# All rows of a two-layer graph network gathered by GpSimd: one-hot row products dropped from the second edge stage and thinned in the first

**Profile.** One profiled execution on the slowest core, in us unless ns is written; L12 is line 12 of the kernel. 1 busy time (PEld: TensorE's weight loads), 2 busy tenths in 40 slices (PEclk: granted clock), 3 DMA queues, 4 the chain that ended last, 5 costly groups with the idle time before them and its releaser, 6 DMA issues.

```text
span 999.1 us, 21920 instructions
## 1 busy us (share of the span) xinstructions
PE 857.5 (86%) x7356; PEld 698.3 (70%) x7356; DVE 812.9 (81%) x1095; ACT 230.9 (23%) x431; POOL 726.1 (73%) x778
## 2 busy tenths in 40 slices
PE   6389999888888888558089999999999999999965
PEld 6389999888888887447057777677676677666654
DVE  6589999888888887457289999999999999999823
ACT  3111111111111111113223332333332333323311
POOL 5767777777777777577777777777777777777654
PEclk9689999999999999859589999999999999999975
DMA  5884444434344443227657877877777778777523
GB/s 127 183 232 141 134 150 130 144 121 152 121 147 126 138 136 106 56 71 262 205 166 234 243 236 227 244 239 230 239 233 240 236 234 242 237 225 240 174 70 85
DMA packets 131524, 178.76 MB, mean 179 GB/s; under 512 B 54009, under 2 KB 65390, under 8 KB 131366
## 3 DMA queue, kind: packets, MB, share of 16 engines
q1 hardware_dynamic: 85350, 99.59, 30.6%
q0 software_dynamic: 23680, 37.86, 18.3%
q10 hardware_dynamic: 22464, 40.90, 11.0%
HBM read 104.40 MB, written 73.91 MB: 178 GB/s over the span
## 4 chain that ended last, share of the span: by engine, by line
PE 47%; POOL 28%; issue 13%; DMA 5%; DVE 4%; SPq 1%; ACT 1%; POOLq 0%; DVEq 0%; ACTq 0%
POOL rows L515 21%; PE ps L1395 19%; PE ps L1357 8%; PE ps L1377 4%; PE ps L1241 4%; PE ps L1352 4%; PE ps L1361 4%; POOL rows L556 2%; DMA place<-same_dram 2%; POOL place L572 2%; POOL seed_rows L538 2%; POOL p_out L531 1%; PE ps L1366 1%; DVE stats L743 1%; PE ps L1277 1%
## 5 line engine op out<-in xcount | busy, mean ns | idle before, releaser
L556 POOL DMA_INDIRECT rows<-b_tab,pick x365 | 346.0, 948 | 111.2 <-issue 104.8
L515 POOL DMA_INDIRECT rows<-p_tab,pick x300 | 290.1, 967 | 101.5 <-issue 89.3
L1241 PE MATMUL ps<-same 128*128 128x192 bf16 x2600 | 224.7, 247 | 0.0
L1395 PE MATMUL ps<-place,p_out 128*128 128x384 bf16 x1275 | 224.3, 326 | 0.0
L1241 PEld LDWEIGHTS ps<-same 128*128 128x128 bf16 x2600 | 214.0, 98 | 0.2
L812 DVE TENSOR_TENSOR same<-ps,agg_t 128x6400 bf16<-128x6400 f16 x52 | 180.5, 3472 | 1.2 <-ACT agg_t L606 0.6
L1395 PEld LDWEIGHTS ps<-place,p_out 128*128 128x128 bf16 x1275 | 120.7, 98 | 70.1 <-issue 0.3
L1047 DVE TENSOR_TENSOR_SCAN fill<-same,fill,ps 128x512 f32<-128x512 f32 (+1 forms) x104 | 133.1, 1280 | 37.6 <-PE ps L1352 37.4
L1069 DVE TENSOR_TENSOR_SCAN scan<-same,scan,ps 128x512 f32<-128x512 f32 (+1 forms) x104 | 130.5, 1255 | 0.7 <-ACT ps L676 0.7
L1357 PE MATMUL ps<-edges,w 128*128 128x512 f32 x208 | 107.4, 598 | 0.0
L909 DVE TENSOR_TENSOR_SCAN scan<-place,scan,ps 128x512 f32<-128x512 f32 (+1 forms) x52 | 66.5, 1279 | 48.4 <-PE ps L1258 48.0
(11 more groups left out here) (141 smaller groups left out, 914.7 us busy)
## 6 DMA issues: line engine op xcount, KB each, us to landing
seed_rows<-seeds SPq DMA_DIRECT2D x52, 512.0 KB
edges<-in_edge_t SPq DMA_DIRECT2D x104, 256.0 KB
seeds<-seed_rows SPq DMA_DIRECT2D x104, 256.0 KB
sum_rows<-back ACTq DMA_DIRECT2D x104, 256.0 KB, 2.2
max_rows<-back ACTq DMA_DIRECT2D x52, 256.0 KB, 2.9
rows<-b_tab,pick POOLq DMA_INDIRECT x365
same<-same_dram SPq DMA_DIRECT2D x6, 944.0 KB
rows<-p_tab,pick POOLq DMA_INDIRECT x300
```

The costliest lines, as they stand in the source:

```text
L515: nc.gpsimd.indirect_dma_start(out=rows[:, k, j, half * FE:(half + 1) * FE], out_offset=None, in_=p_tab[:, :], in_offset=bass.IndirectOffs ...
L556: nc.gpsimd.indirect_dma_start(out=rows[:, k, j, :], out_offset=None, in_=b_tab[:, :], in_offset=bass.IndirectOffsetOnAxis(ap=pick[:, k, j ...
L1241: last = nc.tensor.matmul(row_ps[:, half * NSPLIT * FE:(half + 1) * NSPLIT * FE], hot_src[:, k % 2, t, half, :], parts[:, t, :], start=(t ...
L1395: last = nc.tensor.matmul(row_ps2, hot_src2[:, t, :], b_parts[:, t, 0:NSPLIT * F], start=(t == 0), stop=(t == NT - 1))
```

**Old kernel.**

| what | value |
|---|---|
| time, median of 3 runs | 1003.29 us (1001.08 to 1003.81) |
| the profiled execution's own time, and its span | 1001.19 us, 999.1 us |
| TensorE busy | 857.5 us (86%) |
| VectorE busy | 812.9 us (81%) |
| GpSimd busy | 726.1 us (73%) |
| ScalarE busy | 230.9 us (23%) |
| chain that ended last, by engine | PE 47%, POOL 28%, issue 13%, DMA 5%, DVE 4% |

**Computes.**

```python
h = relu(layernorm(x))
proj  = relu(h @ W_fs + b_fs)                      # 64 wide, a row for each node
agg   = segment_max(proj[src], dst)                # 0 where a node has no edge
x     = x + h @ W_gn + b_gn + agg @ W_gin + b_gin
h = relu(layernorm(x))
msg   = relu([h[dst], h[src], edge_attr, u] @ W1.T + b1)   # for each edge, 128 wide
agg   = segment_sum(msg, dst)
x     = x + relu([h, agg, u] @ W2.T + b2)
```

**Patch.**

- Stage two: all four tiles of each chunk are gathered by GpSimd (416 gathers for 365). The splitting of the `b` rows in three bf16 parts, the one-hot builds on VectorE, the row products on TensorE and their copies on ScalarE are gone.
- Stage one: the `x` rows are gathered too (312 gathers for 300). The fourth place stays a product, made two steps ahead instead of one, in two banks of PSUM. The counts of edges for each node (`hist`) run one round of four steps ahead, and the positions derived from them are worked out within the last four steps.
- The gathers of each node's last row, after stage one and after stage two, wait for the chunks that their node group needs, read from a register, rather than for all stores. After stage one the groups go in another order (0, 1, 4, 5, 2, 3, 6). Nodes without edges fetch a row of zeros, so that their clearing by a mask goes.
- The biases of the node product move into `wgin` as two more rows.

```diff
-            for k in range(RING):
-                pool.wait_ge(stored1[k], 16 * (NCH1 // RING))
-            for t in range(NT):
-                nc.gpsimd.indirect_dma_start(
-                    out=agg1[:, t, :], out_offset=None, in_=max_rows_half[:, :],
-                    in_offset=bass.IndirectOffsetOnAxis(ap=max_at[:, t:t + 1], axis=0),
-                ).then_inc(agg_got[t // TG], 16)
+            pool.wait_ge(blank_stored, 16 * (2 + RING // 2 + RING2 // 2))
+            pool.wait_ge(p_stored, 16 * NG)
+            for q, g in enumerate(MID_GROUPS):
+                needed = pool.value_load(copies1[P - 1:P, ORDER[q]:ORDER[q] + 1], min_val=1, max_val=NCH1 + RING)
+                pool.wait_ge(copied1, needed)
+                pool.sem_inc(turn, 1)
+                for t in g:
+                    nc.gpsimd.indirect_dma_start(
+                        out=agg1[:, t, :], out_offset=None, in_=max_rows_half[:, :],
+                        in_offset=bass.IndirectOffsetOnAxis(ap=max_at[:, t:t + 1], axis=0),
+                    ).then_inc(agg_got[ORDER[q]], 16)
...
@@ gather1 @@
                 for j in range(TPG):
                     for half in range(2):
-                        if not isinstance(i, int) and (k, j, half) == (XK, XJ, 1):
-                            continue
...
@@ gather2 @@
                 pool.sem_inc(turn, 1)
-                each, more = gathers2(k)
-                for j in range(each + more if isinstance(i, int) else each):
+                for j in range(TPC):
                     nc.gpsimd.indirect_dma_start(
                         out=rows[:, k, j, :], out_offset=None, in_=b_tab[:, :],
                         in_offset=bass.IndirectOffsetOnAxis(ap=pick[:, k, j:j + 1], axis=0),
...
-            for k in range(RING):
-                pool.wait_ge(stored2[k], 16 * (NCH // RING))
-            pool.wait_ge(b_stored, 16 * NG)
-            for t in range(NT):
-                nc.gpsimd.indirect_dma_start(
-                    out=agg2[:, t, 0:F], out_offset=None, in_=sum_rows[:, :],
-                    in_offset=bass.IndirectOffsetOnAxis(ap=last_at[:, t:t + 1], axis=0),
-                ).then_inc(agg_got[t // TG], 16)
+            pool.wait_ge(seeded, 16 * NT)
+            for q, g in enumerate(GROUPS):
+                needed = pool.value_load(copies2[P - 1:P, q:q + 1], min_val=1, max_val=NCH + RING)
+                pool.wait_ge(copied2, needed)
+                pool.sem_inc(turn, 1)
+                for t in g:
+                    nc.gpsimd.indirect_dma_start(
+                        out=agg2[:, t, 0:F], out_offset=None, in_=sum_rows[:, :],
+                        in_offset=bass.IndirectOffsetOnAxis(ap=last_at[:, t:t + 1], axis=0),
+                    ).then_inc(agg_got[q], 16)
...
@@ ScalarE @@
+            for k in range(RING):
+                act.wait_ge(stored1[k], 16 * (NCH1 // RING))
+                act.sem_inc(copied1, 1)
...
@@ VectorE, stage one @@
+                if ahead:
+                    hist_hots(i + 1, k)
                 scan1(i, k)
-                if k == 0 and not (isinstance(i, int) and i == 0):
-                    add_x(i - 1)
-                if ahead or k + 2 < RING:
-                    hots(i + (k + 2) // RING, (k + 2) % RING)
-                if (builds and ahead) or (ahead and k + 1 < RING):
-                    hots_x(i + (k + 1) // RING, (k + 1) % RING)
...
                 if ahead or k + 3 < RING:
-                    stage(i + (k + 3) // RING, (k + 3) % RING)
+                    hots(i + (k + 3) // RING, (k + 3) % RING)
+                if ahead:
+                    stage(i + 1, k)
...
@@ VectorE, stage two @@
                 join2(i, k)
-                if not (last and k + 1 >= RING2 - SHARE):
-                    hots2(i + (k + 1) // RING2, (k + 1) % RING2)
-                if k % SHARE == 0 and not (last and k >= RING2 - 2 * SHARE):
-                    stage2(HOTS * i + k // SHARE + 1)
...
@@ TensorE, stage two @@
-            def work2(i, k, last=False):
+            def work2(i, k):
                 front2(i, k)
-                if k % SHARE == SHARE - 1 and not (last and k >= RING2 - 2 * SHARE):
-                    spread2_src(HOTS * i + k // SHARE + 1)
-                if not (last and k >= RING2 - SHARE):
-                    piece2(i, k)
                 if not (isinstance(i, int) and i == 0 and k == 0):
                     back_2(i if k else i - 1, (k - 1) % RING2)
```

More of the change, by code:

```diff
@@ L41 @@
 NSPLIT = 3
[L43 to L47, removed]
 HC = EC // NCH1
+ORDER = [0, 1, 4, 5, 2, 3, 6]
+MID_GROUPS = [GROUPS[q] for q in ORDER]
 PAIR = 2
-XTRA = NCH1 // RING - 1
-XK = 1
-XJ = TPG - 1
 EPS = 1e-5
@@ L143, in gnn_program @@
         same2 = sb("same2", [P, EPAD], u8)
-        sizes = [2 * NT * NSPLIT * FE, 2 * 2 * NT * 2 * P, 4 * NT * FE, 2 * NT * P]
+        sizes = [2 * NT * NSPLIT * FE, 2 * 2 * NT * 2 * P, 4 * NT * FE]
         ends = [sum(sizes[:n + 1]) for n in range(len(sizes))]
-        parts, hot_src, rest, hot_x = (same2[:, e - n:e].bitcast(dt)
-                                       for e, n, dt in zip(ends, sizes, (bf16, bf16, fp32, bf16)))
-        hot_x = hot_x.rearrange("p (t e) -> p t e", t=NT)
+        parts, hot_src, rest = (same2[:, e - n:e].bitcast(dt)
+                                       for e, n, dt in zip(ends, sizes, (bf16, bf16, fp32)))
         parts = parts.rearrange("p (t c) -> p t c", t=NT)
@@ L171, in gnn_program @@
         empty = sb("empty", [P, NT])
-        filled = sb("filled", [P, NT])
+        sum_at_f = sb("sum_at_f", [P, NT])
+        last_chunk = sb("last_chunk", [P, NG], i32)
+        last_chunk_f = sb("last_chunk_f", [P, NG])
+        in_upper = sb("in_upper", [P, 1 + NG])
+        both_halves = sb("both_halves", [P, NG])
+        step1_f = sb("step1_f", [P, NG])
+        copies1 = sb("copies1", [P, NG], i32)
+        copies2 = sb("copies2", [P, NG], i32)
+        last_i = sb("last_i", [P, NT], i32)
         last_f = sb("last_f", [P, NT])
@@ L359, in feed1 @@
                 g = RING * i + k
-                if not isinstance(i, int):
-                    sp.wait_ge(got1[k], 16 * gathers1(k, i))
+                if not (isinstance(i, int) and i == 0):
+                    sp.wait_ge(got1[k], 16 * gathers1(i))
                 sp.dma_start(pick[:, k, 0:2 * TPG], src1[bass.ds(g, 1), :, :].rearrange("o p c -> (o p) c")
@@ L403, in _ @@
                 zero1(0, k)
-            sp.dma_start(src_i2[:, :], src2.rearrange("(n s) p j -> s j p n", s=SHARE)[0, TPG, :, 1:],
-                         allow_slow_non_contiguous=True).then_inc(src2_loaded, 16)
-            with sp.Fori(1, NCH1 // RING) as i:
+            sp.dma_start(max_rows[HALF:, :], zeros[0:1, 0:2 * FE]).then_inc(blank_stored, 16)
+            sp.dma_start(sum_rows[EPAD:, :], zeros[0:1, 0:F]).then_inc(blank_stored, 16)
+            for k in range(RING):
+                feed1(1, k)
+                zero1(1, k)
+            for table, end, tail in ((max_rows, HALF, RING), (sum_rows, EPAD, RING2)):
+                blank = table[end - tail * CH:end, :].rearrange("(b p r) f -> b p (r f)", p=P,
+                                                                r=2 * TPC * F // table.shape[-1])
+                for b in range(blank.shape[0]):
+                    sp.dma_start(blank[b, :, :], zeros[:, :]).then_inc(blank_stored, 16)
+            with sp.Fori(2, NCH1 // RING) as i:
                 for k in range(RING):
@@ L646, in _ @@
                 store1(NCH1 // RING - 1, k)
+            for k in range(RING):
+                act.wait_ge(stored1[k], 16 * (NCH1 // RING))
+                act.sem_inc(copied1, 1)
             def copy_agg1(q):
-                m = len(GROUPS[q])
+                m = len(MID_GROUPS[q])
                 act.wait_ge(agg1_turned, q + 1)
@@ L659, in _ @@
                 norm_std(q, 1)
-            for q, g in enumerate(GROUPS):
+            for q, g in enumerate(MID_GROUPS):
                 relu_ht(q, 1)
@@ L686, in store2, with finish2 @@
                               ).then_inc(stored2[k4], 16)
[L688 to L698, removed]
+            def finish2(i, k):
                 relu2(i, k)
@@ L717, in _ @@
             for k in range(RING2):
-                finish2(NCH // RING2 - 1, k, last=True)
+                finish2(NCH // RING2 - 1, k)
             store2(NCH // RING2 - 1, RING2 - 1)
+            for k in range(RING):
+                act.wait_ge(stored2[k], 16 * (NCH // RING))
+                act.sem_inc(copied2, 1)
             for q, g in enumerate(GROUPS):
@@ L902, in scan1 @@
                                         ALU.is_equal).then_inc(hot_ready, 1)
+            def scan1(i, k):
+                g = RING * i + k
+                peeled = isinstance(i, int) and i == 0
                 if not peeled or k > 0:
@@ L911, in scan1, with work1 @@
                                              ).then_inc(scanned1, 1)
-            dve.wait_ge(same1_loaded, 32)
-            hots_x(0, 0)
+            hist_hots(0, 0)
```

(133 more changed lines are left out.)

306 lines of the change are left out of this document (91 added, 215 removed).

**Effect.** Change in run time: +4.7%.

The changed kernel takes 1049.41 us (median of 8 runs, 1048.41 to 1054.49), the kernel before 1002.55 us, measured beside it. The ratio is 1.0473, 95% interval 1.0454 to 1.0493: slower by 46.9 us. The profiled execution took 1047.77 us, its span is 1046.0 us. Two slow executions of the kernel before (1160.52 and 1780.28 us, beside the first four experiments) are left out of all comparisons.

A forecast was written before the change was run, and what follows sets the result against it. The prediction took GpSimd's count of indirect DMAs to bound the kernel: 79 for added gathers, less 20 for hand-overs, plus 3 for seeds, +62 or 1065 us, then 1063 for the early stall; range 1052 to 1073.

The forecast's parts named there:

- 63 more indirect DMAs: GpSimd, both edge stages: 12 more gathers in stage one, 51 in stage two, at 1.25 us each, +79 us.
- Reading past the chain of waits: Stage two: the chain names TensorE, but GpSimd is as full, its gathers hardly ever waiting for a consumer.
- The hand-overs: GpSimd between gather sets: node gathers start while the final chunks drain, removing waits of 8.6 and 11.0 us.
- a wait of the seeds: Node work: the cleaning still waits for the carry row, so seeds may wait, allowed at 3 us.
- The step that failed: Removed one-hot builds, products and copies lie on engines that will have slack, so they give nothing back.
- The rival of the forecast: VectorE's one-hot builds slow the gathers; at 1.15 us each, 803 DMAs give about 985 us; faster given 0.03.
- the last 25 gathers: Sign against VectorE slowing gathers: the kernel's final gathers ran at the same 1.25 us with VectorE nearly idle.
- An early wait of 4.9 us: GpSimd's early stall of about 5 us: TensorE's earlier first products may take some off, 1065 to 1063 us.

The follow-up runs named there:

- the first four experiments: Changed kernel less 48 gathers: 989.49 us; kernel before plus 51 gathers: 1067.57; changed kernel waiting for all stores: 1067.15; kernel before, one load laid out by partition: 1000.11.

**Why the direction was right and the size was not.**

**The main cause: 63 more indirect DMAs on an engine that was already full.** GpSimd issues one gather every 1.249 us (0.944 us of work and 0.30 us of issue with nothing that it waits for), and from its first gather to its last it waited only 24 us beyond that in the whole kernel before. The change adds 12 gathers in stage one and 51 in stage two: 63 x 1.249 = 78.7 us. Two runs show it from both sides. With 51 gathers added to the kernel before and its one-hot products kept, it took 1067.57 us, 63.8 us more, for 63.7 by the count. With 48 gathers left out of the changed kernel, and the 128 edges of each left out using old rows, it took 989.49 us, 59.9 us less (61.0 by the ratios to the kernel before), for 60 by the count.

**Reading past the chain of waits: right.** The forecast held GpSimd to be as full as TensorE, though the chain of waits (followed back from the last instruction) gave 47% of the span to TensorE in the kernel before, and about 85% of stage two. TensorE was indeed nearly always busy there (349 of 350 us), at 8.58 us for two steps (two sets of its one-hot products start at 583.19 and 591.77). But GpSimd needed 7 x 1.249 = 8.74 us for the same two steps, and lived on a lead, which ran out once (at 880 us TensorE waits 0.58 us for rows). Two limits lay within 2% of each other, and the chain can name only the one that came last each time. Taking the one-hot products away gave nothing: stage two's gathers went on every 1.25 us with TensorE busy 228 us in 350 for 349.

**The hand-overs: right.** The forecast took 20 us off for two waits of GpSimd between its sets of gathers and gave 3 back for a wait of the seeds. The seeds wait 2.8 us. With the waits for all stores put back in the changed kernel alone, it took 1067.15 us, 16.9 us more (ratio 1.0642 for 1.0473). These 17 us, which the forecast also had, are the main gain of the change, and 78.7 us its price.

**The step that failed: VectorE's work put at nothing.** The forecast said that the one-hot builds, products and copies lie on engines with slack and give nothing back, so that only GpSimd's own list of DMAs counts. It priced a gather at its mean in the kernel before, 1.25 us, and had no term for what VectorE does to it. For the one-hot builds of stage two that is right: one of their inputs lies in PSUM, and none of the 79 gathers that started in one was held. But VectorE operations with two inputs in SBUF lengthen a gather that starts during them, and the change removes or moves such operations. In the kernel before, an addition of the biases over all nodes drew one node gather out to 3.22 us; the split of the `b` rows drew two gathers out to 1.29 us each at the start of stage two; the builds for the edge counts drew gathers of stage one out to as much as 1.45 us.

In all, the DMAs were 13.9 us longer than 0.944 us each before, and 5.4 us after: 8.5 of the 13 us that the forecast was too high. Of these, 4.1 us lie in the node gathers after stage one, 3.3 in stage one and 1.4 in stage two, less 0.3 elsewhere. Other traces bear this out: with 51 gathers added to the kernel before, or its one load changed, it is 15.9 and 15.4 us, and three runs built on the changed kernel, those without an added operation on two SBUF inputs, show 5.6 to 6.2. The part in stage one is luck of timing: the 52 builds for the edge counts are in both kernels, and they held 18 gathers for 4.9 us more in all before and 16 for 1.7 us more after, because a gather now mostly starts late in a build.

That the mechanism is VectorE's operands, and not its load, is shown by two runs: an operation of 1.2 us in 88 steps brought the changed kernel to 1100.09 us with both inputs in SBUF, and left it at 1049.26 us with one input in PSUM, at the same length. How much of the 8.5 us each operation gave was read from overlaps in the trace, and not tried one by one.

The rival of the forecast, that VectorE's work makes the gathers slow, was thus half right. It was dismissed because the last 25 gathers ran at 1.25 us with VectorE nearly idle (busy for 8.6 of 32 us). That showed that the common gather is not slowed; it did not show that no gather is. The trace of before held a hint: means of 967 and 1117 ns in the gathers of stage one and of the nodes, beside 946 ns in the last set.

The Trainium skill, page "SBUF — State Buffer", section "Who interferes with whom", says that a VectorE instruction with two SBUF inputs contends with a GpSimd instruction that reads SBUF, and one with at most one SBUF input, outside certain modes, does not; the two runs with the added operation agree (1069 against 944 ns for the mean gather). The same section says that `tensor_tensor` was not seen to stall a DMA in an earlier probe; for these gathers, whose indices lie in SBUF, the measurement decides: they are held.

**The smaller terms.** An early wait of 4.9 us went, of which the forecast counted 2. It blamed TensorE's late first products for it. The trace shows the load of indices stuck 8.56 us behind a load of 6,528 single elements, which the change removes; with that load alone laid out by partition, the kernel before took 3.4 us less (1.4 to 5.3; ratio 0.9966), and 1.8 us of the wait stayed, for TensorE. Another 2.3 us lie ahead of the first gather and behind the end of the last one; no run was made for them, and their cause stays open.

**What to carry to other kernels.**

Before work is moved to an engine, write that engine's own bill: count of instructions times their spacing where it runs without waits, beside the stage's length; an engine that is "busy" 76% of a stage can be full when each instruction has 0.30 us of issue around it. When two engines are within a few per cent of each other, the chain of waits names one, and taking its work away gives nothing until the other has less to do. Then look at the spread of an instruction's durations and not only at its mean: the few long ones can tell which other engine holds it up, and they go or come with that engine's work, and with the moment at which it starts.

**What the runs showed of the hardware.**

- An indirect DMA of GpSimd that starts during a VectorE operation with two SBUF inputs ends 0.80 to 0.83 us after that operation's end, for operations of 0.68, 1.22, 1.82 and 3.49 us. Its own length otherwise is 0.944 us, so it is held from about 0.13 us after its start. The scans and the additions with one input in PSUM, which fill stage two, leave it at 0.944 us.
- Which of the two starts first seems to decide. In the kernel before, gathers that started from 0.02 us ahead to 0.01 us behind the start of a build of 0.68 us for the edge counts took 0.94 us, and the build took 0.70 to 0.73 us; those that started 0.05 to 0.5 us behind it were held.
- Two inputs in SBUF are not the only case: a cast of 416 integers for each partition (0.38 us, one input) held the gather that started in it to 1.12 us, again to 0.81 us after its end, once in the trace of either kernel.
- A load of 6,528 single elements (25.5 KB) took 29 us to land and held the next issue on its queue for 8.56 us; laid out by partition, the same data are 6,400 packets fewer in the whole kernel (131,524 to 125,124, as 128 rows in place of 6,528 elements), and that issue took 0.36 us. The Trainium skill, page "DMA: Bandwidth & Descriptors", section "Rules for kernel authors", says that a strided last dimension becomes one descriptor for each element; the packet count agrees.
- With the products gone TensorE waits for rows between steps, and its granted clock over the 350 us of stage two fell from 1.00, the higher of its two levels (2.4 GHz) throughout, to 0.82, the lower one (1.2 GHz) for part of the time; its 512-column fp32 products rose from 598 to 760 ns in the mean. GpSimd's gathers still came every 1.249 us, so it cost no time that these traces show.
